# Packed turns, an earlier gate product and no table changes in attention a of a four-block kernel

## The chip, the cores and the metric

The kernel runs on one NeuronCore of a Trainium2 chip. Its engines are TensorE (PE in the profile: matmuls and transposes), VectorE (DVE), ScalarE (ACT), GpSimd (POOL) and SyncE (SP, which issues the loads and stores). Each runs its own stream of instructions in order; streams wait for one another by semaphores only. The metric is the device time of one execution in microseconds.

## What is computed

x has 4 batches of 512 tokens of 512 values. Four blocks follow each other, each of them added to x after a layer norm of its input: attention a, a feed-forward block with ternary weights, attention b (16 heads, weights in a 4-bit format with scales, full softmax) and the feed-forward block again. The change lies mostly in attention a, with 16 query heads on 4 key and value heads:

```
qs, ks = softmax(q), softmax(k)                 # over the 128 values of a head
gl = log_sigmoid(k) / 16
S = S * exp(g_t) + k_t v_t ;  o_gla = q_t S     # gated linear attention, step by step
attn = softmax(where(causal, rot(q) rot(k)^T * D**-0.5, min))
o = 0.5 * attn v + 0.5 * o_gla ;  return o @ Wo
_layernorm(x): (x - mean) / sqrt(var + 1e-5)
```

Everything is fp32. A product is made of three matmuls: each operand is split into a high half (a rounded copy) and a low half (the rest), and high by high, low by high and high by low are summed.

## The kernel before

`build_program` runs five phases one after another: `attention_a_phase` (0 to 1130 us of the profile), `ffn_phase` (to 1390), `attention_b_phase` (to 2650) and `ffn_phase` again.

**Attention a** walks over steps s from -7 to 65. A step works on four query heads (group s // 16), one batch (span k = s // 4) and one chunk c = s % 4 of 128 tokens. What a step's output needs was begun in earlier ones: queries of step s+2 are projected (`project_q`), queries of s+1 are turned, scored and exponentiated (`turn_queries`, `scores`, `exponentials`), probabilities of s are turned and multiplied with the values (`turn_probs`, `weigh_values`), and the output of s-1 is projected (`project_out`). The keys of a span are made ahead in four parts: `part(s)` gives r, and r = 0 and 1 project keys and values (`project_kv`), r = 2 multiplies the gates' logarithms with a triangle of ones (`gates`, read by VectorE's `gate_sums`), r = 3 turns the keys. r = 1 falls on chunk c = 0, r = 2 on c = 1, r = 3 on c = 2. The linear attention is the gated queries times gated keys (`linear`), a state carried from chunk to chunk (`outer` on TensorE, `next_state` and `scaled_state` beside it).

Each engine's stream is written out by hand, a list of calls per step. What one engine makes and the other reads is a bank of PSUM with 512 columns. The ones that matter here:

- two banks for all turns (transposes), used in strict rotation by the list `turned`. Its keys are q (queries), p (probabilities of one head against earlier blocks), n (tile of the norm), g (gated queries), c (the halves' sums of `gates`), w (a ternary weight piece), k (keys). `t_free` makes a use wait until the use two before it is out of its bank: for q, g and p that is VectorE's subtract (the low half), which follows ScalarE's copy (the high half); for w it is ScalarE's copy alone (`keep_piece`).
- one bank shared by the keys' projection, the gate sums and the outer product, in the order of the list `shared`; `kv_free` waits for the reader of the use before (`aa_st`, `aa_vlo` or `aa_gsum`).

Probabilities against earlier blocks are turned head by head: `turn_probs(s, h)` puts c transposes of 128 columns into a bank, so a step has four such uses, each with a copy on ScalarE and a subtract on VectorE. The own, masked block of each head goes to another bank.

From step 14 on a step may also make a piece of the second block's ternary weights (`z_made`, 33 pieces in all, one in each step but those with c = 2): VectorE makes it, TensorE turns it, ScalarE copies it, and SyncE stores it at s + 6. Steps 0 to 10 read the weights for their mean (`absolutes` on ScalarE). Weight pieces are fetched by SyncE and split at five places of a step (`pieces_of`, `split_weights`), the first group's Wo between step -1 and 1. ScalarE's square root and its logarithm lie in different tables, which are loaded when it changes from one to the other.

**Attention b** has 8 passes of two heads over four batches, 64 steps. In each, query and key of the next step are projected, the scores' softmax is made in four tiles, turned, and multiplied with the values by halves (`weigh_values(s, 0)` and `(s, 1)`); `project_out` adds a batch's output at the head of the next.

## Time and profile before

| | us |
|---|---|
| median of 3 runs | 2916.77 (2914.21 to 2918.69) |
| the profiled execution | 2916.7 |
| its span, first to last instruction | 2914.9 |
| TensorE busy | 2763.5 (95%) |
| VectorE busy | 1867.8 (64%) |
| ScalarE busy | 1391.4 (48%) |
| GpSimd busy | 794.2 (27%) |
| mean granted clock of TensorE | 0.984 of 2.4 GHz |

The numbers are to be read as follows: TensorE is idle for 151 us of the span in all. A share of busy time is a mean over very different stretches, so the views are taken by stretch. The time between the starts of two neighbouring instructions (the pitch) is what an instruction costs its engine; the duration in a row is longer, since neighbours overlap. Behind a wait the row shows in brackets how long the engine was idle and what released it. TensorE's granted clock has two levels here, 1.2 and 2.4 GHz, shown as 0.50 and 1.00.

### The profile page before, as it was taken

The page shows a single profiled execution, that of the slowest core. Times are in us where ns is not written, and L with a number is a line of the kernel's source. Part 1 is how long each engine was busy: PE and PEld are TensorE (multiplying, and loading weights), DVE is VectorE, ACT ScalarE, POOL GpSimd, SP SyncE. Part 2 cuts the span into 40 slices and gives each one's busy share as a digit, 9 for nine tenths or more (in the row PEclk, how much of TensorE's full clock was granted, in tenths as well). Part 3 has the DMA queues.
Part 4 walks back from the last instruction along what each step waited for, and adds up shares of the span by engine and source line. Part 5 has one row for each costly group of instructions (what it writes and reads, how often), then busy time and mean ns, then how long its engine had stood idle before and what let it go on. Part 6 is the DMA issues. An engine that isn't in the chain of part 4 may idle for free. (4 is left out here: it accounts for less than half of the span.)

```text
span 2914.9 us, 45065 instructions
## 1 busy us (share of the span) xinstructions
PE 2763.5 (95%) x15401; PEld 2338.3 (80%) x15401; DVE 1867.8 (64%) x3781; ACT 1391.4 (48%) x3418; POOL 794.2 (27%) x725
## 2 busy tenths in 40 slices
PE   6899999999999998999889999999999999999999
PEld 5687778777777877888678888888888888887887
DVE  6677767777777675444666766666666676665443
ACT  5676666666665564333344444444444444443332
POOL 2455666666666651100112101010101020000000
PEclk8999999999999999999989999999999999999999
DMA  5333222322232303100003101011201020002000
GB/s 183 107 114 130 99 90 84 112 88 80 96 101 93 104 25 134 37 1 1 1 1 80 37 22 37 23 37 22 37 11 49 1 59 1 1 12 109 15 15 29
DMA packets 94017, 166.00 MB, mean 57 GB/s; under 512 B 10160, under 2 KB 50656, under 8 KB 93792
## 3 DMA queue, kind: packets, MB, share of 16 engines
q1 hardware_dynamic: 93792, 163.12, 18.0%
q8 instruction: 127, 2.08, 0.3%
q14 instruction: 98, 0.80, 0.1%
HBM read 141.85 MB, written 21.23 MB: 56 GB/s over the span
## 5 line engine op out<-in xcount | busy, mean ns | idle before, releaser
L1501 POOL TENSOR_TENSOR ab_w_lo<-ab_w_raw,ab_w_hi 128x1024 fp32r<-128x1024 f32 x16 | 40.3, 2518 | 932.9 <-ACT ab_w_hi L1496 932.9
L1764 ACT ACTIVATE ab_prob<-psum,ab_ng 128x512 f32<-128x512 f32 x256 | 176.3, 689 | 220.0 <-DVE ab_ng L1853 216.6
L1770 ACT ACTIVATE ab_pt_hi<-psum 128x512 fp32r<-128x512 f32 x256 | 139.3, 596 | 186.3 <-PE psum L1649 186.1
L305 DVE TENSOR_TENSOR ffn_hid<-ffn_gate,psum 128x512 f32<-128x512 f32 x88 | 60.5, 687 | 218.0 <-PE psum L84 213.6
L648 POOL TENSOR_SCALAR aa_prob<-aa_prob,aa_ri 128x128 f32<-128x128 f32 (+3 forms) x256 | 136.8, 546 | 223.8 <-DVE aa_ri L1230 223.8
L84 PE MATMUL psum<-g_xt_hi,aa_xs 128*128 128x512 f32 x512 | 194.2, 424 | 1.0 <-DVE g_xt_lo L1145 1.0
L1867 DVE TENSOR_TENSOR ab_pt_lo<-psum,ab_pt_hi 128x512 fp32r<-128x512 f32 x256 | 164.4, 683 | 44.1 <-ACT ab_pt_hi L1770 43.9
L1850 DVE TENSOR_REDUCE ab_mx<-psum 128x1 f32<-128x512 f32 x256 | 175.5, 686 | 0.6 <-DVE ab_ng L1853 0.6
L1016 ACT ACTIVATE aa_prob<-psum,aa_mx 128x128 f32<-128x128 f32 (+3 forms) x256 | 132.4, 523 | 74.8 <-DVE aa_mx L1224 74.4
L84 PE MATMUL psum<-ab_xt_hi,ab_w_hi 128*128 128x512 f32 x384 | 154.2, 402 | 4.5 <-DVE ab_xt_lo L149 4.5
L84 PE MATMUL psum<-ab_pt_hi,ab_v_hi 128*128 128x256 f32 x512 | 149.2, 291 | 7.5 <-DVE ab_pt_lo L1867 7.2
L84 PE MATMUL psum<-ab_xt_lo,ab_w_hi 128*128 128x512 f32 x384 | 153.8, 401 | 0.0
L1861 DVE TENSOR_SCALAR ab_prob<-ab_prob,ab_ri 128x512 f32<-128x512 f32 x256 | 140.4, 549 | 9.1
L84 PE MATMUL psum<-ab_pt_lo,ab_v_hi 128*128 128x256 f32 x512 | 145.0, 283 | 0.0
L84 PE MATMUL psum<-ab_pt_hi,ab_v_lo 128*128 128x256 f32 x512 | 145.0, 283 | 0.0
L1883 DVE TENSOR_TENSOR g_x_res<-g_x_res,psum 128x512 f32<-128x512 f32 x128 | 88.0, 687 | 82.5 <-PE psum L84 81.6
L280 ACT ACTIVATE ffn_h_hi<-ffn_hid 128x512 fp32r<-128x512 f32 x88 | 55.6, 632 | 172.2 <-DVE ffn_hid L305 172.2
L1649 PE MATMUL psum<-g_ident,ab_prob 128*128 128x128 f32 x1024 | 135.4, 275 | 0.9 <-DVE ab_prob L1861 0.6
L1843 DVE TENSOR_TENSOR ab_v_lo<-psum,ab_v_hi 128x512 fp32r<-128x512 f32 x64 | 44.2, 691 | 130.0 <-ACT ab_v_hi L1755 130.0
L1649 PEld LDWEIGHTS psum<-g_ident,ab_prob 128*128 128x128 f32 x1024 | 118.3, 142 | 11.2 <-DVE ab_prob L1861 2.0
L1492 POOL TENSOR_TENSOR ab_w_raw<-ab_w_raw,ab_w_sc 128x512 f32<-128x512 f32 x64 | 83.2, 1305 | 154.1 <-DMA ab_w_sc<-in_wq_scales 49.4
L277 ACT ACTIVATE ffn_gate<-psum 128x512 f32<-128x512 f32 x88 | 52.6, 598 | 144.7 <-PE psum L84 144.6
(296 smaller groups left out, 9335.1 us busy)
## 6 DMA issues: line engine op xcount, KB each, us to landing
aa_xs<-xt_dram SPq DMA_DIRECT2D x112, 512.0 KB, 4.1
aa_z_raw<-in_w SPq DMA_DIRECT2D x66, 256.0 KB, 4.3
w_dram<-g_w SPq DMA_DIRECT2D x33, 256.0 KB, 4.7
xt_dram<-aa_xs SPq DMA_DIRECT2D x16, 512.0 KB, 3.9
wt_a<-w_dram SPq DMA_DIRECT2D x6, 768.0 KB, 12.5
wt_b<-w_dram SPq DMA_DIRECT2D x6, 768.0 KB, 11.7
aa_stage<-in_Wo SPq DMA_DIRECT2D x16, 256.0 KB, 2.7
ab_w_raw<-in_wq_codes SPq DMA_DIRECT2D x8, 512.0 KB, 3.6
```

Of the source, the lines that this page charges most:

```text
L84: ins = pe.matmul(out, lhs, rhs, start=fresh and n == 0, stop=n == len(terms) - 1, skip_group_check=True)
L305: ve.tensor_tensor(hid[:, i % 2, :], gate[:, i % 2, :], x_bank(i, 1), ALU.mult).then_inc(s_hid.sem)
L648: po.tensor_scalar(prob[:, h, 0:wide(n)], prob[:, h, 0:wide(n)], ri[:, h:h + 1], 1.0, ALU.mult, ALU.mult).then_inc(s_norm.sem)
L1016: ac.activation(prob[:, h, 0:wide(n)], b_sc[:, h % 2, 0:wide(n)], ACT.Exp, bias=mx[:, h:h + 1], accum_out=rs[:, h:h + 1]).then_inc(s_exp.sem)
L1492: po.tensor_tensor(part, part, self.sc[:, self.half(h)], ALU.mult).then_inc(self.s_mul.sem)
L1649: ins = pe.transpose(b_t[t % 2][:, j * P:(j + 1) * P], prob[:, t % 2, j * P:(j + 1) * P], g.ident[:, :])
L1764: ac.activation(prob[:, t % 2, :], b_sc[t % 2][:, :], ACT.Exp, bias=ng[:, t:t + 1], scale=SCALE, accum_out=rs[:, t:t + 1]).then_inc(s_exp.sem)
L1770: ac.activation(pt[0][:, :, t * P:(t + 1) * P], b_t[t % 2][:, :].rearrange("p (j t) -> p j t", j=TPB), ACT.Copy).then_inc(s_thi.sem)
L1850: ve.reduce_max(mx[:, t:t + 1], b_sc[t % 2][:, :], AX_X).then_inc(s_mx.sem)
L1861: ve.tensor_scalar(prob[:, t % 2, :], prob[:, t % 2, :], ri[:, t:t + 1], None, ALU.mult).then_inc(s_norm.sem)
L1867: ve.tensor_tensor(pt[1][:, :, toks], b_t[t % 2][:, :].rearrange("p (j t) -> p j t", j=TPB), f32(pt[0][:, :, toks]), ALU.subtract).then_in ...
L1883: ve.tensor_tensor(x, x, bank(use)[:, :], ALU.add).then_inc(s_pj.sem)
```

## The change

1. *Packed turns.* `share(s)` is 4, 2, 1 for c = 1, 2, 3: so many heads share one use of a turning bank, one copy and one subtract (112 uses where there were 192). `turn_probs` on TensorE becomes `turn_past` and `turn_own`, and `project_q` runs its twelve matmuls in one go, behind the past turns of head 0 (and 1).
2. *Norm.* The turn of tile s+7 comes at the head of the step, ahead of the probabilities.
3. *Pieces.* No ternary piece in chunk 1; two in chunk 0 (the second turned behind the linear part, and copied last of ScalarE's step), one in chunk 3. Stores at s + 5.
4. *Keys and gates.* In chunk 0 the second half of the keys is projected right behind the first scores, and ScalarE makes the gate logarithm, the gates' high half and the key exponentials in the same step. In chunk 1 the gate product follows the first scores, and the gate sums come before the outer product in the shared bank; VectorE reads them behind `join(s-1)`, the residual add.
5. *No table changes.* The norm's square root and reciprocal become exp(-0.5 ln(v)) and one Newton step, four small operations on VectorE; the constants' copies move to step -6.
6. *Wo of the first group* is fetched sooner and split at steps -1 and 0.
7. *Attention b.* From step 8 on, except for a pass's last step, `weigh_values(s, 1)` is done in the next step, behind its query projection, and `project_out` is laid between the normalisations on VectorE.

The core of the diff:

```diff
     def deviations(self, ac, q):
-        ac.activation(self.sd[:, four], self.mv[:, four, 1], ACT.Sqrt, bias=self.eps[:, 0:1]).then_inc(self.s_sd.sem)
+        ac.activation(self.sd[:, four], self.mv[:, four, 1], ACT.Ln, bias=self.eps[:, 0:1]).then_inc(self.s_log.sem)
+        ac.wait_ge(self.s_log.sem, self.s_log.at(q))
+        ac.activation(self.sd[:, four], self.sd[:, four], ACT.Exp, scale=-0.5).then_inc(self.s_sd.sem)
...
-        z_made = dict(zip([s for s in range(MEAN + 2, S) if (s + 5) % TPB != 3], range(PIECES)))
+        z_made = dict(zip([(s, y) for s in range(MEAN + 2, S) for y in {0: (0, 1), 3: (0,)}.get(s % TPB, ())], range(PIECES)))
...
+        def share(s):
+            return (0, 4, 2, 1)[s % TPB]
+        def fills(s, h):
+            return share(s) > 0 and h % share(s) == share(s) - 1
...
             turned += [("q", s + 1)] if has(s + 1) else []
-            turned += [("p", s, h) for h in range(GRP)] if has(s) and s % TPB > 0 else []
             turned += [("n", s + 7)] if 0 <= s + 7 < TILES else []
+            turned += [("p", s, h) for h in range(GRP) if fills(s, h)] if has(s) else []
+            turned += [("c", k)] if r == 2 else []
             turned += [("g", s + 1)] if has(s + 1) else []
             turned += [("t",)] if s == MEAN else []
-            turned += [("w", z_made[s])] if s in z_made else []
+            turned += [("w", z_made[s, 0])] if (s, 0) in z_made else []
             turned += [("f", t) for t in {S - 1: (0, 1), S: (2, 3)}.get(s, ())]
-            turned += [("c", k)] if r == 2 else []
             turned += [("k", k, 0), ("k", k, 1)] if r == 3 else []
+            turned += [("w", z_made[s, 1])] if (s, 1) in z_made else []
+            shared += [("kv", k, r)] if r in (0, 1) else [("gs", k)] if r == 2 else []
             shared += [("u", s)] if has(s) and s % TPB < TPB - 1 else []
-            shared += [("kv", k, r)] if r in (0, 1) else [("gs", k)] if r == 2 else []
...
+            if i == 0 and t > 1:
+                return {(6, 3): [(i, "o", 0)], (6, 4): [(i, "o", 1)], (7, 3): [(i, "o", 2)], (7, 4): [(i, "o", 3)]
+                        }.get((t, place), [])
...
-                    z_done.setdefault(s + 6, []).append(j)
+                    z_done.setdefault(s + 5, []).append(j)
...
+                def turn_past(s, h):
+                    c = s % TPB
+                    if c > 0:
+                        first = h - h % share(s)
+                        full = first + share(s) - 1
+                        bank = t_bank("p", s, full)
+                        pe.wait_ge(s_norm.sem, s_norm.at(s, h))
+                        if h == first:
+                            pe.wait_ge(*t_free("p", s, full))
+                        for j in range(c):
+                            col = (j * share(s) + h - first) * P
+                            ins = pe.transpose(bank[:, col:col + P], prob[:, h, j * P:(j + 1) * P], g.ident[:, :])
+                        if h == full:
+                            ins.then_inc(s_tp.sem)
...
ScalarE, a step:
+                    if has(s + 1) and r != 3:
+                        turn_gated(s + 1)
+                    if r == 1:
+                        log_gate(k)
+                    if has(s + 2):
+                        exp_q(s + 2)
...
                     if has(s + 1):
                         exponentials(s + 1, (2, 3))
                     if r == 1:
-                        copy_kv(k, 1)
-                        log_gate(k)
+                        split_gates(k)
+                        exp_k(k)
                     if r == 3:
                         high_keys(k)
+                    if (s, 1) in z_made:
+                        keep_piece(z_made[s, 1])
...
VectorE, a step:
                     if has(s - 1):
                         join(s - 1)
+                    if r == 1:
+                        gate_of(k)
+                    if r == 2:
+                        gate_sums(k)
+                    if has(s) and s % TPB < TPB - 1:
+                        next_state(s)
...
attention b:
+        def deferred(s):
+            return s >= STEPS and s % STEPS != STEPS - 1
...
                     if s + 1 < ALL:
                         project("q", s + 1)
+                    if deferred(s - 1):
+                        weigh_values(s - 1, 1)
```

Three places show how instructions stand in a row now. In these rows `aa_zev` is the count of ternary pieces copied out of their bank, `aa_norm` that of probabilities normalised, `aa_qtlo` and `aa_qgtlo` those of low halves of turned queries and gated queries, `aa_rot` that of rotated queries, `aa_plo` that of low halves of turned probabilities; `g_ident` is the identity with which TensorE turns, `aa_rot` and `aa_qe` are the queries that it turns.

**First, TensorE where step 16 (chunk 0) ends and step 17 (chunk 1) begins.** Before:

```order
L84 MATMUL psum<-aa_qgt_hi,aa_kgt_hi 128x512 [waits aa_diag,aa_kgtlo,aa_qgtlo]
...
L84 MATMUL psum<-aa_pt_hi,aa_v_hi 128x512 [waits aa_dlo,aa_olo]
L84 MATMUL psum<-aa_pt_lo,aa_v_hi 128x512
L84 MATMUL psum<-aa_pt_hi,aa_v_lo 128x512
L754 MATMUL psum<-g_ident,aa_rot 128x128 [waits aa_qgtlo,aa_rot]
L754 MATMUL psum<-g_ident,aa_rot 128x128 x3
L793 MATMUL psum<-g_ident,aa_prob 128x128 [waits aa_zev,aa_norm]
L797 MATMUL psum<-g_ident,aa_prob 128x128 [waits aa_lnm]
L84 MATMUL psum<-g_xt0_hi,aa_xs 128x512 [waits aa_add,aa_qraw,aa_xs2]
L84 MATMUL psum<-g_xt0_lo,aa_xs 128x512
```

After:

```order
L85 MATMUL psum<-aa_qgt_hi,aa_kgt_hi 128x512 [waits aa_diag,aa_kgtlo,aa_qgtlo]
...
L894 MATMUL psum<-g_ident_b,aa_z_tern 128x128 [waits aa_qgtlo,aa_ztern]
L894 MATMUL psum<-g_ident_b,aa_z_tern 128x128 x3
L85 MATMUL psum<-aa_pt_hi,aa_v_hi 128x512 [waits aa_dlo,aa_olo]
...
L784 MATMUL psum<-g_ident,aa_rot 128x128 [waits aa_zev,aa_rot]
L784 MATMUL psum<-g_ident,aa_rot 128x128 x3
L827 MATMUL psum<-g_ident,aa_prob 128x128 [waits aa_zev,aa_norm]
L827 MATMUL psum<-g_ident,aa_prob 128x128 [waits aa_norm]
L85 MATMUL psum<-g_xt0_hi,aa_xs 128x512 [waits aa_add,aa_qraw,aa_xs2]
```

A ternary piece now lies behind the linear part (`aa_qgt` times `aa_kgt`), and the first turn of probabilities waits for a later piece than before.

**Second, ScalarE at the end of chunk 0's step**, from the gated queries' high half (`aa_qgt_hi`) to the next step's turned queries (`aa_qt_hi`). Before:

```order
L1009 ACTIVATE aa_qgt_hi<-psum 128x512 [waits aa_tqg]
L955 ACTIVATE aa_qe,aa_qsum<-aa_raw_q,aa_qmx 128x128 [waits aa_qinv,aa_tqg,aa_qmx]
L955 ACTIVATE aa_qe,aa_qsum<-aa_raw_q,aa_qmx 128x128 x3
L1057 ACTIVATE g_w0<-psum 128x512 [waits aa_zst1,aa_ztw]
L1016 ACTIVATE aa_prob,aa_rs<-psum,aa_mx 128x256 [waits aa_tpd,aa_ri,aa_mx]
L1016 ACTIVATE aa_prob,aa_rs<-psum,aa_mx 128x256
L946 ACTIVATE aa_raw_k<-psum 128x256 [waits aa_krot2,aa_kmx,aa_ke,aa_pv,aa_gate,aa_kv]
L947 ACTIVATE aa_v_hi<-psum 128x256
L971 ACTIVATE aa_gl<-aa_raw_k 128x512 [waits aa_glo,aa_kraw]
L973 ACTIVATE aa_gl<-aa_gl 128x512 [waits aa_nabs]
L975 ACTIVATE aa_gl<-aa_gl 128x512 [waits aa_ge]
L1005 ACTIVATE aa_qt_hi<-psum 128x512 [waits aa_tq]
```

After:

```order
L1060 ACTIVATE aa_qgt_hi<-psum 128x512 [waits aa_tqg]
L1022 ACTIVATE aa_gl<-aa_raw_k 128x512 [waits aa_glo,aa_kraw]
L1024 ACTIVATE aa_gl<-aa_gl 128x512 [waits aa_nabs]
L1026 ACTIVATE aa_gl<-aa_gl 128x512 [waits aa_ge]
L1006 ACTIVATE aa_qe,aa_qsum<-aa_raw_q,aa_qmx 128x128 [waits aa_qinv,aa_tqg,aa_qmx]
L1006 ACTIVATE aa_qe,aa_qsum<-aa_raw_q,aa_qmx 128x128 x3
...
L1108 ACTIVATE g_w0<-psum 128x512 [waits aa_zst1,aa_ztw]
L1067 ACTIVATE aa_prob,aa_rs<-psum,aa_mx 128x256 [waits aa_tpd,aa_ri,aa_mx]
L1067 ACTIVATE aa_prob,aa_rs<-psum,aa_mx 128x256
L1031 ACTIVATE aa_gate2_hi<-aa_gl 128x512 [waits aa_dec,aa_gate]
L1015 ACTIVATE aa_ke,aa_ksum<-aa_raw_k,aa_kmx 128x128 [waits aa_kglo,aa_tk,aa_kinv,aa_kmx]
L1015 ACTIVATE aa_ke,aa_ksum<-aa_raw_k,aa_kmx 128x128 x3
L1108 ACTIVATE g_w0<-psum 128x512 [waits aa_zst2,aa_ztw]
L1056 ACTIVATE aa_qt_hi<-psum 128x512 [waits aa_tq]
```

The gate logarithm (three operations on `aa_gl`) moved ahead of the query exponentials (`aa_qe`), and the gates' high half (`aa_gate2_hi`), the key exponentials (`aa_ke`) and a second piece (`g_w0`) came in behind the exponentials of the scores.

**Third, TensorE in the middle of chunk 1's step and VectorE beside it**: `aa_kg2` are the gated keys of the outer product, `aa_wo` the output weights. TensorE before:

```order
L793 MATMUL psum<-g_ident,aa_prob 128x128 [waits aa_plo,aa_norm]
L797 MATMUL psum<-g_ident,aa_prob 128x128
L84 MATMUL psum<-aa_v_hi,aa_kg2_hi 128x128 [waits aa_vlo,aa_kglo]
L84 MATMUL psum<-aa_v_lo,aa_kg2_hi 128x128
L84 MATMUL psum<-aa_v_hi,aa_kg2_lo 128x128
L84 MATMUL psum<-aa_qgt_hi,aa_state2_hi 128x512 [waits aa_olo,aa_slo]
L84 MATMUL psum<-aa_qgt_lo,aa_state2_hi 128x512
L84 MATMUL psum<-aa_qgt_hi,aa_state2_lo 128x512
L84 MATMUL psum<-aa_wo_hi,aa_o2_hi 128x512 [waits aa_add,aa_qraw,aa_olo]
```

TensorE after:

```order
L85 MATMUL psum<-aa_wo_lo,aa_o2_hi 128x512
L85 MATMUL psum<-aa_wo_hi,aa_o2_lo 128x512
L85 MATMUL psum<-aa_v_hi,aa_kg2_hi 128x128 [waits aa_vlo,aa_kglo,aa_gsum]
L85 MATMUL psum<-aa_v_lo,aa_kg2_hi 128x128
L85 MATMUL psum<-aa_v_hi,aa_kg2_lo 128x128
L85 MATMUL psum<-aa_kt_hi,aa_qt_hi 128x384 [waits aa_exp]
L85 MATMUL psum<-aa_kt_lo,aa_qt_hi 128x384
L85 MATMUL psum<-aa_kt_hi,aa_qt_lo 128x384
```

VectorE before:

```order
L1259 SCALAR_TENSOR_TENSOR aa_state<-aa_state,aa_factor,psum 128x128 [waits aa_slo,aa_u]
L1265 SCALAR_TENSOR_TENSOR aa_state2_lo<-aa_state,aa_factor,aa_state2_hi 128x128 [waits aa_shi]
L1219 TENSOR_TENSOR aa_qgt_lo<-psum,aa_qgt_hi 128x512 [waits aa_qgthi]
L1280 TENSOR_TENSOR g_x_res<-g_x_res,psum 128x512 [waits aa_add,aa_wo]
L1224 TENSOR_REDUCE aa_mx<-psum 128x2 [waits aa_exp,aa_sc]
L1168 COPY aa_decay<-psum 128x8 [waits aa_fsum,aa_dec]
L1171 TENSOR_TENSOR aa_fsum<-aa_decay 128x3 [waits aa_factor,aa_decay]
L1173 TENSOR_SCALAR aa_gsum<-psum 128x512 [waits aa_kg]
L1236 TENSOR_TENSOR aa_lin<-psum,aa_keep 128x512 [waits aa_con5,aa_dlo,aa_lin]
```

VectorE after:

```order
L1272 TENSOR_TENSOR aa_qgt_lo<-psum,aa_qgt_hi 128x512 [waits aa_qgthi]
L1333 TENSOR_TENSOR g_x_res<-g_x_res,psum 128x512 [waits aa_add,aa_wo]
L1221 COPY aa_decay<-psum 128x8 [waits aa_fsum,aa_dec]
L1224 TENSOR_TENSOR aa_fsum<-aa_decay 128x3 [waits aa_factor,aa_decay]
L1226 TENSOR_SCALAR aa_gsum<-psum 128x512 [waits aa_kg]
L1312 SCALAR_TENSOR_TENSOR aa_state<-aa_state,aa_factor,psum 128x128 [waits aa_slo,aa_u]
L1277 TENSOR_REDUCE aa_mx<-psum 128x2 [waits aa_exp,aa_sc]
L1318 SCALAR_TENSOR_TENSOR aa_state2_lo<-aa_state,aa_factor,aa_state2_hi 128x128 [waits aa_shi]
L1289 TENSOR_TENSOR aa_lin<-psum,aa_keep 128x512 [waits aa_con5,aa_dlo,aa_lin]
```

On TensorE the outer product went behind the last output matmul and waits for the gate sums too; on VectorE the gate sums (`aa_decay`, `aa_fsum`, `aa_gsum`) stand directly behind the residual add (`g_x_res`), and the new state (`aa_state`) behind them.

## Rows read from the trace of the kernel before

**Rows 1.** Windows view: stretch, us, busy (count) of PE, PEld, DVE, ACT, POOL; PEclk, DMA, GB/s.

```profile
60.00:100.00 40.00, 28.28 (x160) 23.38 (x159) 24.60 (x53) 24.18 (x76) 17.87 (x19) 0.91 0.28 93
100.00:1115.00 1015.00, 952.74 (x5547) 800.41 (x5546) 741.35 (x1546) 634.38 (x1946) 614.24 (x591) 0.99 0.28 92
```

**Rows 2.** TensorE's waits, 100 to 1115 us: releaser, total us, times, longest us.

```profile
PE psum L793 <- DVE aa_qt_lo L1214: 29.1, 29, 1.9
PE psum L84 <- DVE aa_qgt_lo L1219: 15.6, 12, 2.1
PE psum L793 <- DVE aa_kgt_lo L1198: 7.4, 13, 0.6
PE psum L746 <- DVE aa_xs L149: 3.9, 2, 1.9
```

**Rows 3.** TensorE's waits, 60 to 100 us.

```profile
PE psum L797 <- DVE aa_lin L1236: 7.4, 2, 7.0
```

**Rows 4.** Timeline of ScalarE at the start: start, us, operation, idle before.

```profile
75.83 0.63 ACT L929 ACTIVATE aa_wo_hi<-aa_stage 128x512 fp32r<-128x512 f32 x1 [5.09 <-DMA aa_stage<-in_Wo]
```

**Rows 5.** Timeline of TensorE, chunk 0 of a span and the next step's head.

```profile
412.77 0.31 PE L84 MATMUL psum<-aa_v_hi,aa_kg_hi 128*128 128x128 f32 x1
...
413.13 0.45 PE L84 MATMUL psum<-aa_wo_hi,aa_o_hi 128*128 128x512 f32 x1
...
414.59 0.60 PE L762 MATMUL psum<-g_ident,aa_qe 128*128 128x128 f32 x4
...
416.44 0.40 PE L855 MATMUL psum<-g_ident_b,aa_z_tern 128*128 128x128 bf16 x4
...
417.61 0.33 PE L84 MATMUL psum<-aa_wkv_hi,aa_xs 128*128 128x256 f32 x1
...
420.52 0.39 PE L84 MATMUL psum<-aa_qgt_hi,aa_kgt_hi 128*128 128x512 f32 x1
...
421.92 0.60 PE L754 MATMUL psum<-g_ident,aa_rot 128*128 128x128 f32 x4
...
424.58 0.30 PE L793 MATMUL psum<-g_ident,aa_prob 128*128 128x128 f32 x1 [0.35 <-DVE aa_qt_lo L1214]
```

**Rows 6.** Timeline of ScalarE, chunk 0 and chunk 1 of the same span.

```profile
415.98 0.40 ACT L1037 ACTIVATE aa_state_hi<-aa_state,aa_factor 128x128 fp32r<-128x128 f32 x1 [0.56 <-DVE aa_state L1257]
...
418.31 0.58 ACT L1057 ACTIVATE g_w<-psum 128x512 fp32r<-128x512 bf16 x1
...
418.88 0.47 ACT L1016 ACTIVATE aa_prob<-psum,aa_mx 128x256 f32<-128x256 f32 x1
...
421.27 0.64 ACT L971 ACTIVATE aa_gl<-aa_raw_k 128x512 f32<-128x512 f32 x1
...
423.13 0.58 ACT L1005 ACTIVATE aa_qt_hi<-psum 128x512 fp32r<-128x512 f32 x1
...
426.11 0.63 ACT L980 ACTIVATE aa_gate_hi<-aa_gl 128x512 fp32r<-128x512 f32 x1 [0.91 <-DVE aa_gl L1161]
...
431.77 0.39 ACT L964 ACTIVATE aa_ke<-aa_raw_k,aa_kmx 128x128 f32<-128x128 f32 x1
...
433.31 0.57 ACT L1009 ACTIVATE aa_qgt_hi<-psum 128x512 fp32r<-128x512 f32 x1
```

**Rows 7.** Timeline of VectorE, end of the same chunk 1.

```profile
434.53 0.68 DVE L1280 TENSOR_TENSOR g_x_res<-g_x_res,psum 128x512 f32<-128x512 f32 x1
...
435.12 0.95 DVE L1224 TENSOR_REDUCE aa_mx<-psum 128x2 f32<-128x768 f32 x1
...
436.30 0.17 DVE L1168 COPY aa_decay<-psum 128x8 f32<-128x8 f32 x1 [0.22 <-PE psum L84]
...
437.78 0.67 DVE L1236 TENSOR_TENSOR aa_lin<-psum,aa_keep 128x512 f32<-128x512 f32 x1
```

**Rows 8.** The windows view of 3.3 us behind that chunk's gate product.

```profile
437.20:440.50 3.30, 3.30 (x12) 2.71 (x11) 1.25 (x3) 0.30 (x3) 1.32 (x2) 0.50 0.00 0
```

**Rows 9.** TensorE's waits, 1535 to 2620 us (attention b).

```profile
PE psum L84 <- DVE ab_pt_lo L1867: 5.4, 30, 0.2
```

More of the change, by code:

```diff
@@ L1074, in _ @@
                         copy_kv(k, 0)
-                    if has(s):
+                    if s == -4:
+                        norm.deviations(ac, 1)
+                    if has(s) and share(s) > 1:
                         turn_probs(s, 1)
-                    if r == 2:
-                        split_gates(k)
-                    if r == 3:
-                        gate_sums(k)
                     if s == -2:
@@ L1090, in _ @@
                     if has(s):
+                        if share(s) == 1:
+                            turn_probs(s, 1)
                         turn_probs(s, 2)
```

261 lines of the change are left out of this document (146 added, 115 removed).

## The prediction

> **What bounds the kernel now.** I read the busy time by stretch first [rows 1]: in attention a's steady part, 100 to 1115 us, TensorE is busy 952.74 of 1015 us, and no other engine above 742. It is the bound, and since the change gives it the same matmuls and transposes (in another order), the time can move only by its waits and by its clock. So the second view is its list of waits there [rows 2]: 29.1 us on the low half of the turned queries (29 waits, up to 1.9 us), 15.6 us of the gate product on the low half of the turned softmaxed queries, 7.4 on the turned gated keys, 3.9 on loaded rows of x. Third, the start has one wait of 7.0 us [rows 3]. Fourth, the timelines of two neighbouring steps (chunk 0 and chunk 1 of a span) give the pitch of everything that moves [rows 5 to 7]. Profiled execution: span 2914.9, time 2916.7, so 1.8 us lie outside the span; the median of the three runs is 2916.77, and the sum is made against 2916.7.
>
> **Waits that go.** (1) Packed turns. Before, the second turn of probabilities reaches its bank after six of twelve projection matmuls, and waits until the low half of the turned queries is out of it; the row at 424.58 is one such wait, 2.66 us after the turn of the queries began at 421.92 [rows 5]. Now the second use of that bank comes after all twelve matmuls, six more of 0.235 us (1.41 us). Waits of up to 1.9 us, mean 1.0, are covered but for a few tenths: 28.5 of 29.1 goes. (2) The gate product moves up, from the end of chunk 1 to its middle, right behind the first scores, and takes its bank after a use that is long read out: 15.2 of 15.6 goes. (3) The turned gated keys' 7.4 and the 3.9 on x go with the new order of the bank: 7.4 + 3.9. Sum 55.0 of waits. (4) The clock. Waits are often followed by a stretch at 1.2 GHz: some two microseconds behind the gate product of this same chunk 1 the granted clock is 0.50, from 437.2 to 440.5 [rows 8]. A stretch of 3.4 us at half rate does 1.7 us less work. I count seven in the steady part, 7 x 1.7 = 12 us (its mean clock of 0.99 over 1015 us [rows 1] says about as much: 10), and let them go with their waits. (5) The start. ScalarE stands 5.09 us before 75.83 until the first piece of Wo lands [rows 4], and TensorE 7.0 us behind it [rows 3]; now the pieces are fetched and split a step or two earlier. The waits on that value are 7.4 us, and the clock's mean of 0.91 over these 40 us [rows 1] loses 3.6 more: 11.0. (6) Attention b: a value product waits 30 times on the second half's low part, 5.4 us [rows 9]; deferring it behind the next projection frees about 5.0. The gain so far is 55.0 + 12 + 11.0 + 5.0 = 83.0.
>
> Costed at nothing: no table loads, but four small VectorE operations and a second activation per norm; the first norm gains about half a microsecond and the later ones of the start lose it again (bounds -4 and +4 for the start: the nearest rows are the waits that (5) names). In attention b three such norms stand in a row that TensorE waits for, about 0.6 us each: +2. The fewer copies out of banks (112 pairs for 192) shorten ScalarE's and VectorE's work, which bounds nothing here by itself.
>
> **New wait 1, at the head of chunk 1.** In chunk 0 a second ternary piece is turned on TensorE right behind the linear part, and ScalarE copies it out as the last thing of its step. In the order of turns the first packed turn of chunk 1 stands two uses behind that piece, so it waits for the copy (the first order piece: the wait on `aa_zev` at L827). Between these two lies almost nothing on TensorE and a long list on ScalarE, because in the same chunk ScalarE got the gate logarithm, the split gates and the key exponentials. From the start of TensorE's turn of the softmaxed queries: TensorE needs 1.85 us for it and six output matmuls (414.59 to 416.44), outer product 0.36 (412.77 to 413.13), ternary piece and scores 1.17 (416.44 to 417.61), linear part and values 1.40 (420.52 to 421.92), the second piece 0.2 and the turn of the queries 0.43 (four transposes each, of two bytes and four): 5.41 us, the keys' 2.91 us having moved ahead of it [rows 5]. ScalarE can begin 0.64 us after the same point, and has the four operations from 415.98 to 418.88 (state, gated queries, query exponentials, the first piece: 2.90), the gate logarithm 1.86 (421.27 to 423.13), one pair of exponentials 0.92, the gates' high half 0.53, the key exponentials 1.54 (431.77 to 433.31) and the second piece 0.57: 8.96 us [rows 6]. TensorE waits 8.96 - 5.41 = 3.5 us, of which the 0.1 that ScalarE's pitch hides is let off: 3.4, in 11 steps (17, 21 ... 57): **37.5 us**. Bounds 2.8 and 4.0 each: 31 and 44. Queued behind the waiting turn on TensorE is everything, the next projection first; ScalarE itself loses nothing.
>
> **New wait 2, before the outer product of chunk 1.** The gate sums and the outer product share a bank, in that order now, so the outer product waits until VectorE has read the gate sums (`aa_gsum`, third order piece). VectorE does that only behind the residual add, which waits for the last output matmul, the very instruction ahead of the outer product on TensorE. From there: add 0.59, decay and its sums 0.88, gate sums 0.60 (434.53 to 437.78 with the row maxima of 1.2 us left out) [rows 7], plus 0.1 for the handover: 2.2 us, in 15 steps (1, 5 ... 57): **33.6 us**. Bounds 1.5 (TensorE late by itself) and 2.6: 22 and 39. Scores and the linear part queue behind it.
>
> **New wait 3, early steps.** While tiles are still being normalised (steps 1, 2, 3, 5, 6, 7), the norm's turn now lies between the turn of the queries and that of the probabilities, so the latter waits for the low half of the queries just turned. That takes 2.66 us from the turn's start [rows 5] and TensorE has 0.86 us of turns to fill it: 1.8 at most where ScalarE is free. Where it runs on time the other engines' earlier start takes a part, about 1 us in four steps; at steps 1 and 5 ScalarE comes late by sums of absolutes, and I put 5 us each: with 1 us more at step 9, **15 us**, bounds 6 and 20.
>
> **The clock again.** 11 waits of 3.4 and 15 of 2.2 us are longer than those after which it fell before. I take a fall after 9 of the 11, after 8 of the 15, and after three early ones: 20 x 1.7 = **34 us**, bounds 14 x 1.7 = 24 and 30 x 1.7 = 51. The row that this rests on is one place [rows 8], so it is the softest term. The Trainium skill ("TensorE: Matmul & The Clock Gate", Part 1) says that the ramp penalty is under 1% of a typical kernel span. Taken as a cap, that is an estimate of 29 us for all of them, and the sum would be 5 us lower; the rows of before do not contradict it (clock 0.984 over the span), but they hold no such row of regular waits.
>
> **The sum.** 2916.7 - 83.0 + 2 + 37.5 + 33.6 + 15 + 34 = 2955.8, so **2955 us**, 1.3% slower.
>
> **The rivals.**
> A: *the change delivers as meant*. ScalarE's chain in chunk 0 is not behind, and VectorE reads the gate sums in time: 2916.7 - 83.0 + 2 = 2836. Against it stand the two orders: the copy that is waited for is the last of ScalarE's step, and the add stands ahead of the gate sums on VectorE. For it, ScalarE is busy only 634 of 1015 us [rows 1]; but that is a mean over the four chunks.
> B, the one on the other side: *ScalarE is not late at the head of chunk 1*. The price is its 37.5 us and the 9 falls that follow it (15). It decides at a chain of 5.4 us from the turn of the softmaxed queries; it would hold if the gate logarithm had run ahead of that turn, in ScalarE's idle time beside the keys' projection, and the key exponentials not been due in that step. Then wait 2 and 3 remain: 2955 - 37.5 - 15 = 2902, faster by 0.5%. In the order of ScalarE the logarithm stands behind the gated queries, so I don't expect it.
> C: *the waits come, the clock stays*. Falls after few of them: 2955 - 34 = 2921, no change.
> D: *more than I count*: ScalarE's backlog of chunk 0 reaches into chunk 1's scores, and no wait gets shorter behind a fall. The upper bounds add 6.5 + 5.4 + 5 + 17 = 34 us: 2989.
>
> **How the numbers follow.** Forecast with its bounds (2919 to 2989): 0.64, D at its upper end within it; A 0.09; B 0.15; C 0.10; the rest 0.02 above. A measurement of this kernel tells about 0.2% (6 us) from no change. Faster: A, B and a fifth of C, 0.26; same: over half of C, 0.07; slower: 0.67. The range leaves A out: **2893 to 2986**. Of the forecast's own range only its uppermost end is left out.
>
> **What would show it.** In TensorE's list of waits between 100 and 1115 us: the query lows nearly gone, a turn of probabilities (L827) that waits for ScalarE's piece at L1108 with some 37 us in 11 waits, and an outer product that waits for the gate sums (L1226) with some 33 in 15. TensorE's busy time in that stretch higher by the half-rate stretches, its clock at 0.97 rather than 0.99; in attention b the value product's waits gone; at the start no wait of 7 us on the linear part. The prediction is wrong if either of the two new waits is under 1 us each, or if the clock stays at 0.99 beside them.

## The result and the profile after

| | us |
|---|---|
| before, median of 4 runs | 2917.73 (2914.21 to 2921.26) |
| changed kernel, median of 4 runs | 2959.97 (2958.07 to 2963.33) |
| ratio, 95% interval | 1.0139 (1.0115 to 1.0163) |
| span of the profiled execution | 2956.0 (before 2914.9) |

1.4% slower; the forecast was 2955. The point is right to 5 us, and that is in part luck: two of its parts were wrong by some 15 us each and cancel. Two rows of TensorE show where: the first matmul of attention b and that of the last phase (start, duration, operation, idle before). Before:

```profile
1389.92 0.47 PE L84 MATMUL psum<-g_xt_hi,ab_w_hi 128*128 128x512 f32 x1 [2.24 <-PEq L68]
...
2664.35 0.47 PE L84 MATMUL psum<-g_xt_hi,g_w 128*128 128x512 f32 x1 [2.73 <-PEq L68]
```

and after:

```profile
1449.52 0.47 PE L85 MATMUL psum<-g_xt_hi,ab_w_hi 128*128 128x512 f32 x1 [2.25 <-PEq L69]
...
2705.46 0.47 PE L85 MATMUL psum<-g_xt_hi,g_w 128*128 128x512 f32 x1 [2.85 <-PEq L69]
```

Up to attention b the changed kernel takes 59.6 us more (1449.52 - 1389.92), all of it in attention a; attention b takes 18.5 us less (1255.94 for 1274.43). The working of the prediction says +42 and -3.

TensorE's waits between 100 and 1150 us (releaser, total us, times, longest us), which answer [rows 2]:

```profile
PE psum L827 <- ACT g_w L1108: 33.9, 11, 3.8
PE psum L85 <- DVE aa_gsum L1226: 32.7, 15, 2.9
PE psum L827 <- DVE aa_qt_lo L1267: 8.8, 8, 2.4
PE psum L827 <- POOL aa_prob L678: 7.7, 11, 2.7
PE psum L784 <- ACT g_w L1108: 5.4, 11, 0.9
PE psum L156 <- issue: 4.5, 1, 4.5
```

The three waits of before that (1) to (3) let go, 52 us and more, are gone down to 8.8 (which are the new wait 3). The two new ones stand in their places with the forecast counts: 33.9 us in 11 (37.5 forecast; 39.3 with the 5.4 that the turn of the queries waits for the other piece), and 32.7 in 15 (33.6 forecast). The windows view over the long stretch of [rows 1] (stretch, us, busy and count of TensorE, its weight load, VectorE, ScalarE, GpSimd, clock, DMA share, GB/s):

```profile
100.00:1115.00 1015.00, 921.30 (x5254) 781.58 (x5255) 683.47 (x1381) 597.39 (x1776) 582.07 (x559) 0.96 0.27 92
```

TensorE's idle time in this stretch rose by 31.4 us (952.74 - 921.30 of busy time), for some 26 by the terms that fall into it (37.5 + 33.6 + 10 - 55.0; the other 5 of wait 3 lie at step 1). Its clock is 0.96 where it was 0.99: 0.03 of 1015 us are 30 us of work not done, the second large part of the loss. One boundary of chunk 0 and chunk 1 shows the first wait. ScalarE from the gated queries to the next step's turned queries:

```profile
436.64 0.60 ACT L1060 ACTIVATE aa_qgt_hi<-psum 128x512 fp32r<-128x512 f32 x1 [1.17 <-PE psum L792]
...
440.82 0.57 ACT L1108 ACTIVATE g_w<-psum 128x512 fp32r<-128x512 bf16 x1
...
444.25 0.58 ACT L1108 ACTIVATE g_w<-psum 128x512 fp32r<-128x512 bf16 x1
444.73 0.59 ACT L1056 ACTIVATE aa_qt_hi<-psum 128x512 fp32r<-128x512 f32 x1
```

and TensorE beside it:

```profile
436.00 0.60 PE L792 MATMUL psum<-g_ident,aa_qe 128*128 128x128 f32 x4
...
440.04 0.40 PE L894 MATMUL psum<-g_ident_b,aa_z_tern 128*128 128x128 bf16 x4
...
441.54 0.63 PE L784 MATMUL psum<-g_ident,aa_rot 128*128 128x128 f32 x4 [0.35 <-ACT g_w L1108]
444.98 0.66 PE L827 MATMUL psum<-g_ident,aa_prob 128*128 128x128 f32 x2 [2.81 <-ACT g_w L1108]
```

The list is the forecast one, in its order and length: ScalarE begins 0.64 us after TensorE's turn at 436.00, and its last copy starts at 444.25 and ends at 444.83: 8.8 us, forecast 8.96. TensorE stands from 442.17 on at the turn of the probabilities. The second wait, VectorE and TensorE in chunk 1:

```profile
455.93 0.69 DVE L1272 TENSOR_TENSOR aa_qgt_lo<-psum,aa_qgt_hi 128x512 fp32r<-128x512 f32 x1 [2.13 <-ACT aa_qgt_hi L1060]
456.70 0.69 DVE L1333 TENSOR_TENSOR g_x_res<-g_x_res,psum 128x512 f32<-128x512 f32 x1
457.30 0.16 DVE L1221 COPY aa_decay<-psum 128x8 f32<-128x8 f32 x1
457.50 0.43 DVE L1224 TENSOR_TENSOR aa_fsum<-aa_decay 128x3 f32<-128x3 f32 x1
457.85 0.68 DVE L1226 TENSOR_SCALAR aa_gsum<-psum 128x512 f32<-128x512 f32 x1
```

```profile
454.67 0.60 PE L792 MATMUL psum<-g_ident,aa_qe 128*128 128x128 f32 x4
...
456.27 0.39 PE L85 MATMUL psum<-aa_wo_hi,aa_o_lo 128*128 128x512 f32 x1
458.58 0.33 PE L85 MATMUL psum<-aa_v_hi,aa_kg_hi 128*128 128x128 f32 x1 [1.92 <-DVE aa_gsum L1226]
```

The add starts when the last output matmul (456.27) ends, and the gate sums follow it.

### The profile page after: what moved, and what is told of

Its sections match the earlier page's. It is cut to its first block and busy times, and to the rows that moved or that the text cites. A ratio compares the mean times of both kernels' runs of the same rounds, so it can differ in the third digit from the quotient of the medians.

```text
span 2956.0 us, 44940 instructions
## 1 busy us (share of the span) xinstructions
PE 2770.2 (94%) x15401; PEld 2364.6 (80%) x15401; DVE 1855.9 (63%) x3749; ACT 1373.2 (46%) x3341; POOL 788.9 (27%) x725
## 5 line engine op out<-in xcount | busy, mean ns | idle before, releaser
L1277 DVE TENSOR_REDUCE aa_mx<-psum 128x2 f32<-128x256 f32 (+3 forms) x128 | 105.0, 820 | 45.8 <-PE psum L85 45.6
L85 PEld LDWEIGHTS psum<-g_xt_hi,aa_xs 128*128 128x128 f32 x512 | 107.0, 209 | 25.0 <-DVE g_xt_lo L1198 1.9
L1554 POOL TENSOR_TENSOR ab_w_raw<-ab_w_raw,ab_w_sc 128x512 f32<-128x512 f32 x64 | 83.5, 1309 | 155.5 <-DMA ab_w_sc<-in_wq_scales 53.8
L827 PE MATMUL psum<-g_ident,aa_prob 128*128 128x128 f32 x384 | 70.9, 286 | 56.5 <-ACT g_w L1108 33.9
```

Source lines behind the costliest of these rows:

```text
L85: ins = pe.matmul(out, lhs, rhs, start=fresh and n == 0, stop=n == len(terms) - 1, skip_group_check=True)
L827: ins = pe.transpose(bank[:, col:col + P], prob[:, h, j * P:(j + 1) * P], g.ident[:, :])
L1277: ve.tensor_reduce(mx[:, pair[0]:pair[1] + 1], b_sc[:, :, 0:wide(n)], AX_X, ALU.max, negate=True).then_inc(s_mx.sem)
L1554: po.tensor_tensor(part, part, self.sc[:, self.half(h)], ALU.mult).then_inc(self.s_mul.sem)
```

## The experiments

All are edits of the changed kernel unless said; the kernel before ran beside them, with medians of 2917.5 to 2919.9. The changed kernel's 2959.97 us stands for it throughout, so differences from it of a few us are to be read with care.

**Is each wait what it was taken for?** First the second piece's copy moved up on ScalarE, then the gate sums ahead of the add on VectorE, then both:

```diff
+                    if (s, 1) in z_made:
+                        keep_piece(z_made[s, 1])
                     if r == 1:
                         split_gates(k)
                         exp_k(k)
-                    if (s, 1) in z_made:
-                        keep_piece(z_made[s, 1])
```

> The changed kernel with one edit: in chunk 0 ScalarE copies the second ternary piece ahead of the gates' high half and the key exponentials, no longer behind them. Theory (the wait at the head of chunk 1 is ScalarE's list of work between TensorE's turn of the softmaxed queries and that copy): 0.53 + 1.54 = 2.07 us of the list go from in front of the copy, so the turn of probabilities waits some 1 us instead of 3.1 in 11 steps, its total falls from 33.9 to about 12 us, and with a few falls of the clock fewer the time goes from 2960 to 2930-2938. Rival (ScalarE is simply overloaded in chunk 0, and the arrears come out at another place): the wait moves to the gate product or the turned queries and the time gains under 10 us, above 2950.

2939.73 us (1.0068 of before, 1.0052 to 1.0083), 20 below the changed kernel and 2 above the expected range. The wait on the piece:

```profile
PE psum L827 <- ACT g_w L1108: 11.3, 11, 1.8
...
PE psum L827 <- POOL aa_prob L678: 16.1, 25, 2.7
```

22.6 us of 11 x 2.07 = 22.8 went, so the list is the cause. GpSimd's normalised probabilities took over 8 of them.

```diff
+                    if r == 2:
+                        gate_sums(k)
                     if has(s - 1):
                         join(s - 1)
-                    if r == 2:
-                        gate_sums(k)
```

> The changed kernel with one edit: in chunk 1 VectorE reads the gate sums ahead of the residual add, not behind it. Theory (the outer product waits only because its bank's reader stands behind an add that waits for the last output matmul): the 32.7 us in 15 waits on the gate sums go to under 3, the clock falls some 6 to 10 times less, together 2913-2925 us. Rival (VectorE comes late to that place anyway, by its own work): a wait of 1 us or more stays in each of the 15, and the time is above 2940.

2955.51 us (1.0123, 1.0105 to 1.0141): only 4 us, and the interval overlaps the changed kernel's. 25.2 us of the 32.7 stay in the 15 waits, so the theory as it stood fell. VectorE in that run:

```profile
525.00 0.69 DVE L1272 TENSOR_TENSOR aa_qgt_lo<-psum,aa_qgt_hi 128x512 fp32r<-128x512 f32 x1 [2.13 <-ACT aa_qgt_hi L1060]
...
525.79 1.19 DVE L1224 TENSOR_TENSOR aa_fsum<-aa_decay 128x3 f32<-128x3 f32 x1
526.91 0.68 DVE L1226 TENSOR_SCALAR aa_gsum<-psum 128x512 f32<-128x512 f32 x1
527.51 0.67 DVE L1333 TENSOR_TENSOR g_x_res<-g_x_res,psum 128x512 f32<-128x512 f32 x1
```

The rival's reason, that VectorE is late by its own work, isn't it either: VectorE stands idle for 2.13 us at 525.00, behind the low half of the gated queries, which waits for ScalarE and, through it, for TensorE's turn just ahead of the last six output matmuls. The add was the second of two late things in front of the gate sums.

> Both edits in one kernel. Theory (two waits at two places, independent): the gains add up, 2880-2900 us, faster than the kernel before the change by about 1%. Rival (they hide one another, or the clock falls depend on the sum of waits): less than the two single gains together, above 2905.

2925.36 us (1.0021, 1.0011 to 1.0031), 35 below the changed kernel, where the single gains are 20 and 4. The expected 2880-2900 is missed, as the second edit gives so little, but the rival's reason (one hides the other) isn't it either, for the two gain more together than singly. The clock gains by both: its mean from 100 to 1115 us is 0.98 here, where it was 0.97 and 0.96.

**The gate sums one call higher**, ahead of the gated queries' low half:

```diff
                     split_weights(s, 2)
+                    if r == 2:
+                        gate_sums(k)
                     if has(s + 1) and r != 3:
                         turn_gated(s + 1)
```

> The changed kernel with VectorE's gate sums placed one call further up than in the run that put them ahead of the residual add: now also ahead of the low half of the gated queries. Theory (in that run VectorE stood 2.13 us idle until ScalarE's gated queries came, and the gate sums stood behind that wait; the bank could be read in it): the 25.2 us of waits in 15 left there go to under 5, and with fewer falls of the clock the time is 2912-2926 us. Rival (the gate sums themselves, 0.17 + 1.19 + 0.6 us, are too slow beside GpSimd's work): 1 us stays in each of 15, above 2938.

2924.60 us (1.0014, 0.9999 to 1.0029), as the theory has it; the wait is 2.8 us in 3. So new wait 2 costs 35 us in all, and it is a wait by order, not by work. One row beside it surprised: `aa_fsum`, an addition of three numbers, took 1.19 us at 525.79 above and 0.43 us at 457.50; its cause is in the last section.

**The second piece in chunk 3**, on top of that:

```diff
-for y in {0: (0, 1), 3: (0,)}
+for y in {0: (0,), 3: (0, 1)}
```

> As the last, and the second ternary piece made in chunk 3 in place of chunk 0. Theory (the wait at the head of chunk 1 exists only because that piece's copy is ScalarE's last work of chunk 0 and the turn's bank hangs on it): both waits on the piece, 33.9 and 5.4 us, vanish, with some 15 us of half-rate stretches' cost: 2858-2882 us, 1.3 to 2.1% faster than the kernel before the change. Rival (ScalarE's chain of chunk 0 stays 8.4 us long and the next late thing is its copy of the turned queries or GpSimd's normalised probabilities): about 2 us in each of 11 steps comes back under another name, 2890-2905 us.

2941.54 us (1.0059, 1.0040 to 1.0079), 17 us *above* the run before it, worse than the rival. The waits on the piece are down to 3.9 us, and others stand there. Its largest wait, and GpSimd's and TensorE's rows at one of them:

```profile
PE psum L827 <- POOL aa_prob L678: 51.9, 28, 2.9
```

```profile
479.16 4.00 POOL L701 TENSOR_SCALAR aa_z_tern<-aa_z_raw,aa_z_small 128x512 bf16<-128x512 f32 x2
483.14 1.35 POOL L678 TENSOR_SCALAR aa_prob<-aa_prob,aa_ri 128x512 f32<-128x512 f32 x2
```

```profile
483.88 0.55 PE L827 MATMUL psum<-g_ident,aa_prob 128*128 128x128 f32 x3 [2.38 <-POOL aa_prob L678]
```

Two pieces for chunk 3 are begun back to back on GpSimd at the end of chunk 2, 4.0 us, and the normalisation of the probabilities queues behind them. The prediction has no term for that engine; this run's rival names it, at about 2 us in 11 steps, where it is 28 waits. They are of two kinds. In chunk 1 they are shorter (1.31 us before the turn at 450.50), and GpSimd is idle itself there, until VectorE has made the reciprocals (`aa_ri`):

```profile
449.97 0.93 POOL L678 TENSOR_SCALAR aa_prob<-aa_prob,aa_ri 128x256 f32<-128x256 f32 x2 [1.42 <-DVE aa_ri L1283]
```

**The norm's turn back behind the probabilities'** (bank order, TensorE, ScalarE and VectorE alike; in chunk 0 behind the first scores, ahead of the keys' projection that needs the tile):

```diff
-            turned += [("n", s + 7)] if 0 <= s + 7 < TILES else []
             turned += [("p", s, h) for h in range(GRP) if fills(s, h)] if has(s) else []
             turned += [("c", k)] if r == 2 else []
+            turned += [("n", s + 7)] if 0 <= s + 7 < TILES else []
```

> As the last, and the norm's turn back behind the turns of the probabilities (and behind the first scores in chunk 0). Theory (in steps -4, 0 and 4 TensorE stands 9.9, 7.9 and 4.5 us at the head of the step for a normalised tile, and eight later waits of 8.8 us on the turned queries come from the norm's turn ahead of the probabilities): half or more of these 31 us go, 2840-2866 us. Rival (the tile is as late for its later place, since VectorE makes it in the same order): within 6 us of the run before this one.

2924.79 us (1.0011, 0.9997 to 1.0026), 17 us below the last: about half of the 31 us named, as the theory has it, though far above its 2840-2866, which counted on more. What it relieves stands in the changed kernel's start, VectorE and then TensorE at the head of step 1:

```profile
83.24 0.69 DVE L1198 TENSOR_TENSOR aa_wo_lo<-aa_stage,aa_wo_hi 128x512 fp32r<-128x512 f32 x1 [0.53 <-ACT aa_wo_hi L980]
83.85 0.16 DVE L135 SCALAR_TENSOR_TENSOR aa_ln_stats<-aa_ln_mv,aa_ln_sd 128x4 f32<-128x4 f32 x1
84.05 0.17 DVE L138 TENSOR_TENSOR aa_ln_stats<-aa_ln_stats,aa_ln_sd 128x4 f32<-128x4 f32 x1
...
84.65 0.55 DVE L147 TENSOR_SCALAR aa_ln_xn<-g_x_res,aa_ln_mv,aa_ln_rstd 128x512 f32<-128x512 f32 x1
```

```profile
85.30 1.09 PE L156 MATMUL psum<-g_ident,aa_ln_xn 128*128 128x128 f32 x4 [7.86 <-issue]
```

VectorE makes the reciprocal deviations at the head of its next step, behind its whole list of this one, and last behind a piece of Wo (83.24) that ScalarE splits behind its new key work; for that piece alone it is idle only 0.53 us. The change removed TensorE's wait on Wo [rows 3, 4] and put one of 7.9 us on the norm in its place. With the turn late again, the tile is waited for no more at this place, but TensorE then stands 5.5 us for GpSimd's probabilities there, and 5.5 us for the gates' low half at 31.93 us: all of TensorE's listed waits in the first 100 us fall from 39.8 in the run before to 32.8 us only.

**Attention b alone, from both sides.** The changed kernel with no step deferred, and the kernel before with the deferral only:

```diff
-            return s >= STEPS and s % STEPS != STEPS - 1
+            return False
```

> The changed kernel without the deferral in attention b (no step defers its second value product). The deferral was predicted to be worth 5 us, but attention b as a whole came out 18.6 us shorter than before. Theory (the deferral alone gives that, most of it in waits too short for the list of waits): attention b is some 18 us longer again, 2976-2982 us. Rival (the deferral gives its 5 us of listed waits, and the rest is the norm's form or the clock): 2963-2968 us.

2978.83 us (1.0202, 1.0187 to 1.0217), 19 above the changed kernel.

> The kernel before the change with attention b's deferral alone (norm, tables and attention a as before). Theory (the deferral is worth some 18 us by itself): 2900-2904 us where the kernel before takes 2919. Rival (it is worth that only with the norm's new form, which takes the table loads out of attention b's first steps): 2910-2915 us.

2903.62 us (0.9942, 0.9923 to 0.9961), 16 below before. The deferral alone gives 16 to 19 us, and so the 18.5 us. Why the list of waits showed 5: the same 600 us of attention b in the kernel before and in this one,

```profile
1800.00:2400.00 600.00, 594.50 (x3509) 512.34 (x3508) 405.50 (x828) 259.30 (x520) 61.47 (x40) 1.00 0.13 29
```

```profile
1800.00:2400.00 600.00, 598.00 (x3567) 522.96 (x3567) 405.85 (x839) 262.06 (x526) 61.28 (x40) 1.00 0.11 29
```

hold 3509 and 3567 matmuls, 1.65% more, while TensorE is busy only 0.6% longer. The greater part of the gain was no idle time in the profile at all. One of the 30 waits of [rows 9] in the kernel before shows where it hides:

```profile
2003.55 0.40 PE L84 MATMUL psum<-ab_k_hi,ab_q_lo 128*128 128x512 f32 x1
2004.12 0.39 PE L84 MATMUL psum<-ab_pt_hi,ab_v_hi 128*128 128x256 f32 x1 [0.18 <-DVE ab_pt_lo L1867]
2004.35 0.28 PE L84 MATMUL psum<-ab_pt_lo,ab_v_hi 128*128 128x256 f32 x1
```

The list counts 0.18 us. But the second start comes 0.57 us after the first, where the same product starts its successor after 0.23 us elsewhere in this step (2003.32 to 2003.55), and the third 0.23 after the second, where 0.12 is usual (2004.46 to 2004.58): 0.45 us lost in all. An estimate from this one place is 30 x 0.45 = 13.5 us for the listed 5.4. A second group of short waits that [rows 9] leaves out, 3.6 us in 17 on nothing that the profile shows, falls to 0.7 in 3 besides.

**The norm's form**: square root, table load, reciprocal as before, in the changed kernel.

```diff
-        ... ACT.Ln ... ; ac.activation(self.sd[:, four], self.sd[:, four], ACT.Exp, scale=-0.5)
+        ... ACT.Sqrt ... ; ac.preload_act_table_set(TABLE)
```

> The changed kernel with the norm's old form: square root, a table load on either side of it, one reciprocal. Theory (the four VectorE operations cost over a microsecond each where GpSimd is at work, 1.18 and 1.16 us at 34.0 and 35.5, and so they eat what the table loads of 1.28 us had cost): the time stays within 4 us of the changed kernel's 2961. Rival (the loads were on the path in attention a's start and attention b's first steps, as the change has it): 5 us or more slower, above 2966.

2967.24 us (1.0160, 1.0135 to 1.0186): 7 us slower, at the rival's edge, but the interval overlaps the changed kernel's (1.0115 to 1.0163). Over its first 60 and next 40 us the clock is 0.80 and 0.87, where the changed kernel has 0.83 and 0.91; the run without the deferral, which has the new form, shows the same 0.80 and 0.87, so the form need not be the reason. In that run attention b starts at 1455.23 us, in this one at 1454.11. And the kernel with the deferral alone has the old form too, and its attention b (1256.8 us by the first matmuls) is as short as the changed kernel's 1255.9. So no gain of the new form is shown. That its small operations cost something is: TensorE's wait for the normalised tile at step -3 is 8.2 us here and 9.9 in the changed kernel.

**The pieces put together.** Gate sums sooner, norm's turn late, and the copy moved up instead of the piece:

> The changed kernel with three edits: the gate sums ahead of the gated queries' low half (2924.6 us by itself), the norm's turn behind the probabilities' (worth 17 us between two earlier runs), and the second piece, still in chunk 0, copied ahead of the gates' high half and the key exponentials (worth 21 us by itself). Theory (three independent causes, so the gains add up): 2924.6 - 17 - 21 = 2887, in 2878-2897 us. Rival (GpSimd's normalised probabilities take over, 1 us or more in each chunk 1): above 2903.

2885.06 us (0.9879, 0.9856 to 0.9902), forecast 2887. In place of the moved copy, ScalarE's key work back to the next step, where it stood before the change:

```diff
+                    if r == 2 and s > 0:      # ScalarE, next step
+                        exp_k(k)
...
+                    if (s, 1) in z_made:
+                        keep_piece(z_made[s, 1])
                     if r == 1:
+                        log_gate(k)
+                    if r == 1 and s < 0:
                         split_gates(k)
                         exp_k(k)
```

> As the last in the first two edits; in place of the third one, ScalarE's key work of chunk 0 is spread: the piece is copied first, then the gate logarithm; the gates' high half and the key exponentials go to the next step, where they stood before the change. Theory (the wait at the head of chunk 1 is the length of ScalarE's list ahead of the copy: it is now 0.64 + 2.90 + 0.92 + 0.57 = 5.0 us against TensorE's 5.4): the wait on the piece is under 3 us in all, the time 2862-2886 us, 10 to 20 below the last. Rival (the keys being late moves the wait to the gate product): at or above the last run's time.

2924.93 us (1.0018, 1.0003 to 1.0032), 40 above the last: as slow as the rival has it, but not for its reason, as its list has no wait on the gate product. Shortening the list did shorten the wait on the piece (7.4 us in 11, for 11.3), and GpSimd's probabilities became the late ones, the largest part of it. Below their wait stand the rows of VectorE and GpSimd in front of one of them, at 436.98:

```profile
PE psum L829 <- POOL aa_prob L678: 33.4, 26, 3.1
```

```profile
433.73 0.69 DVE L1225 SCALAR_TENSOR_TENSOR aa_gl<-aa_raw_k,aa_gl 128x512 f32<-128x512 f32 x1 [2.58 <-ACT aa_gl L1031]
...
436.45 0.93 POOL L678 TENSOR_SCALAR aa_prob<-aa_prob,aa_ri 128x256 f32<-128x256 f32 x2 [8.55 <-DVE aa_ri L1294]
```

GpSimd has nothing in front of it there; it is idle until VectorE's reciprocals come. VectorE stood idle for 2.58 us before them, since ScalarE makes the gate logarithm (`aa_gl`) behind the piece now, and VectorE's product with it stands ahead of the reciprocals. So it is the logarithm's later place that costs at this wait. Whether the gates' high half and the key exponentials alone would do well in the next step, no run shows. Last, on the best of these, the reciprocals at the head of each step:

```diff
+                    if has(s):
+                        row_sums(s, (2, 3))
                     if has(s + 1):
                         turn_queries(s + 1)
-                    if has(s):
-                        row_sums(s, (2, 3))
```

> The run of 2885 us (gate sums sooner, norm's turn late, second piece copied first) with one edit more: at the head of each step VectorE makes the reciprocals of heads 2 and 3 ahead of the low half of the turned queries, not behind it. Theory (the largest wait left in attention a, 17.9 us in 23 on GpSimd's normalised probabilities, comes from those reciprocals standing behind a value that ScalarE makes late): it falls below 8 us, and the time to 2868-2879 us. Rival (GpSimd is late by its own queue, the gates' low half of 1.3 us ahead of the normalisation): the wait stays above 13 us and the time within 4 us of 2885.

2866.41 us (0.9827, 0.9811 to 0.9843), a little below the forecast range and 1.7% faster than the kernel before. Its wait on the probabilities, 17.9 us in 23 before this edit, and its busy time (as above):

```profile
PE psum L827 <- POOL aa_prob L678: 7.6, 13, 1.9
```

```profile
100.00:1115.00 1015.00, 967.12 (x5645) 819.64 (x5644) 730.84 (x1489) 631.52 (x1874) 605.45 (x590) 0.99 0.29 97
```

This version beats both kernels. Against the changed one it differs in four places of the hand-written order: the gate sums, the norm's turn, the piece's copy and the reciprocals.

## Why the prediction came out as it did

*Waits that go, (1) to (3).* Right: [rows 2]'s 29.1, 15.6, 7.4 and 3.9 us are not in the list after, but for wait 3. No run undid the packing or the gate product's place alone, so what each gives is read from the lists.

*(5), the start.* Wrong. 11.0 us were to be gained; the wait on Wo of 7.0 went and 7.9 on the norm's tile came, and the clock from 60 to 100 us is 0.91 as before. The fourth turn of the queries starts at 103.77 us, before at 101.14. Wait 3 had a 5 us term at steps 1 and 5, at which 7.9 and 4.5 were measured, but for another reason: not the turned queries' bank under ScalarE's arrears but the tile itself, made on VectorE behind its list of the step before (at step 1 with a Wo piece last in it, at step 5 without one). The eight waits on the turned queries are 8.8 us. With them wait 3 is 21.2 us for 15, over its bound of 20. In the first 60 us the list of waits of the changed kernel has one more of this kind, 9.9 us at step -3 (1.9 before), and the place of the first turn of queries moved by 4 us, the upper bound.

*New wait 1.* Right in place, count and size: 39.3 us with both turns for 37.5; moving 2.07 us of the list took 22.6 us out of it.

*New wait 2.* Right in place, count and size (32.7 for 33.6; its own terms add up to 2.17 us, or 32.6 in 15), its cause half right. The term puts it all down to the residual add; the run that moved the gate sums ahead of the add gained 4 us, since the gated queries' low half stood there too and ends at about the same time. Only ahead of both did it go.

*Not foreseen.* GpSimd's normalised probabilities: 7.7 us in 11 waits. Packing brings two heads' turns to one place and the third and fourth ahead of the scores, and so they are asked for sooner; that this is the cause is argued, not shown. It is small here, and it was the largest wait of four of the experiments.

*The clock.* Undersized. Net of the stretches let go, 34 - 12 - 4 = 18 us were forecast; the mean clock went from 0.99 to 0.96, 30 us. The prediction's cross-check by the Trainium skill ("TensorE: Matmul & The Clock Gate", Part 1) misreads its own row: a clock of 0.984 over 2914.9 us is 47 us lost, 1.6% of the span, and so the kernel before did contradict a cap of 1%.

*Attention b.* The term that failed most: 5 us, read from the list of waits [rows 9], measured 16 to 19 by two runs. The mechanism was right; what failed is that the listed idle time was taken for what such short waits cost, 0.18 us for 0.45 at the one shown. The sum over attention a was 17 us too low and the one over attention b 15 too high, and so the profiled executions come within 2 us of the forecast and the medians within 5. Rival B's mechanism was tested: with the list shortened by 2.07 of the 3.4 us that it stands beyond the break-even the time fell by 20 us, where B's price in proportion is 32, since GpSimd's wait grew by 8. Rival C fell with the clock at 0.96. Rival A's 2836 was reached by no run; the best of them is 2866.

## What to carry to other kernels

Where two engines' instructions share banks in rotation, read for each use which engine's *last* instruction of the step frees it, and add up that engine's list from a common event; that gave the waits here within a few per cent. Before moving a read up, list everything that stands ahead of it on its engine, and what each waits for: the second late thing shows itself only when the first is gone. Moving a call costs nothing by itself but takes its place in five queues; the engine with the most idle time (GpSimd here) became the late one as soon as work was put in front of one small operation that TensorE needs, or in front of what that operation waits for. And where neighbours overlap, a list of waits understates short ones: compare the pitch of the instructions, or their number in equal stretches, as in attention b.

## What the runs showed of the chip

Equal busy time isn't equal clock. These two runs, the one with both pieces in chunk 3 and the one with the keys later, have the same TensorE busy time over the same stretch to 0.2%, one at 0.96 and the other at 0.99 of the clock:

```profile
100.00:1115.00 1015.00, 940.81 (x5359) 800.18 (x5358) 694.48 (x1414) 609.48 (x1821) 595.29 (x573) 0.96 0.28 92
```

```profile
100.00:1115.00 1015.00, 939.26 (x5437) 790.99 (x5435) 731.47 (x1441) 613.47 (x1834) 597.88 (x580) 0.99 0.28 92
```

Their largest waits are 51.9 us in 28 and 33.4 us in 26 (1.9 and 1.3 us each); the run with the longer single waits has the slower clock. Their length alone doesn't settle it: the run with the norm's turn late has 53.8 us in 29 such waits, also 1.9 us each, at 0.97. And the changed kernel's attention a shows 0.96 in one execution and 0.95 in another, with the same code (the run without the deferral). The Trainium skill ("TensorE: Matmul & The Clock Gate", Part 1) puts the ramp penalty under 1% of a typical kernel span, which would be an estimate of at most 30 us here. The trace doesn't agree for this kernel: its clock of 0.976 over 2956.0 us is 71 us lost, 2.4%, and 0.04 of 1015 us, 41 us, lie in this stretch alone.

Small additions and products of two tensors on VectorE took 0.17 us or up to 1.2 us with the same operands. Two of the norm's four at the start of the changed kernel, and GpSimd beside them:

```profile
34.04 1.18 DVE L138 TENSOR_TENSOR aa_ln_stats<-aa_ln_stats,aa_ln_sd 128x4 f32<-128x4 f32 x1
...
35.47 1.16 DVE L142 TENSOR_TENSOR aa_ln_rstd<-aa_ln_stats,aa_ln_sd 128x4 f32<-128x4 f32 x1
```

```profile
33.94 1.27 POOL L668 TENSOR_TENSOR aa_turn<-aa_raw_k,aa_sin 128x512 f32<-128x512 f32 x1
35.35 1.26 POOL L672 TENSOR_TENSOR aa_krot<-aa_krot,aa_turn 128x512 f32<-128x512 f32 x1
```

VectorE's end at 35.22 and 36.63, GpSimd's at 35.21 and 36.61: each time the small operation, begun while GpSimd's ran, ended with it. So do `aa_fsum` at 525.79 above (526.98; GpSimd 525.71 + 1.26 = 526.97) and at 457.50 (457.93; GpSimd 456.64 + 1.27 = 457.91), while the same product took 0.17 us at 84.05, where GpSimd was idle from 82.56 to 85.97. The Trainium skill ("SBUF — State Buffer", SBUF: two separate sides) has VectorE's operations with two operands in SBUF and those of GpSimd that read SBUF share one pair of ports, which one of them holds for its whole instruction. The trace agrees, to 0.02 us in these four. It bears on this kernel where such an operation lies on a path: 2 us in the norm's four at the start, up to 1 us in the gate sums.
